# Three attention layers of a graph network in one program, with the setup of their weights in the sweep ahead of them

## The chip, the cores and the metric

One Trainium2 chip; the kernel runs on one core. The metric is the device time of one execution in microseconds (us). TensorE is PE in the profile's rows, VectorE is DVE, ScalarE is ACT, GpSimd is POOL, and SP issues most DMAs. Each engine runs its own list of instructions and waits only on semaphores.

## The reference

A graph of 3125 nodes with 64 features and 53125 edges, sorted by destination. Four layers follow each other, each with a residual and a norm: ten hops of propagation, a weighted sum over neighbours, three attention layers, and three weighted hops with matrices theta.

```python
x = _layernorm(x + _L0_gnn_ref(x, src, dst))
x = _layernorm(x + _L1_gnn_ref(x, edge_index, edge_weight, L1_gnn_eps))
x = _layernorm(x + _L2_gnn_ref(x, edge_index, edge_attr_3, L2_gnn_W_node, L2_gnn_W_e1, L2_gnn_b_e1, L2_gnn_W_e2, L2_gnn_b_e2, L2_gnn_Wa1, L2_gnn_ba1, L2_gnn_Wa2, L2_gnn_ba2, L2_gnn_bias, L2_gnn_ln_g, L2_gnn_ln_b))
x = _layernorm(x + _L3_gnn_ref(x, edge_index, edge_weight, L3_gnn_theta_forward, L3_gnn_theta_backward))
```

The attention layers, which the change is about:

```python
for l in range(3):
    h_in = h
    hx = h @ W_node[l]
    ef = relu(edge_attr @ W_e1[l] + b_e1[l]) @ W_e2[l] + b_e2[l]
    att_in = concatenate([hx[dst], hx[src], edge_attr])
    a = sigmoid(relu(att_in @ Wa1[l] + ba1[l]) @ Wa2[l] + ba2[l])
    out = segment_sum(a * (hx[src] + ef), dst) + bias[l]
    out = _layer_norm(out, ln_g[l], ln_b[l])
    if l < 2: out = relu(out)
    h = out + h_in
```

## The kernel before

Nodes stand in 25 blocks of 128. Edges stand in buckets by (destination block, source block), one tile of 128 edges each, with one further tile per destination block: 26 tiles a block, in seven groups, six of four tiles and one of two.

The program is a chain of parts. Each part is a `Block` with a list for every engine, and all engines meet at its end. `send_and_build` sends the edge records to their buckets by indirect DMAs of POOL, and builds from them, block by block, 0/1 matrices (`hot_rows`), attribute columns and rows of summed weights in DRAM; SP loads a block's records once the chunks of edges that it needs have landed (`chunk_landed`). `hop_layer` does the ten hops. `weighted_layer` is norm 0, the load of epsilon, then one sweep (`row_sweeps`, L2405): SP loads 25 rows of weights of 1600 KB into a ring of ten, VectorE clears the diagonal in each, TensorE multiplies them in pairs, then norm 1.

`attention_by_bucket` (L2914) then loads the records again for `dst_loc`, and runs `layer_weights` (56 small DMAs into `raw`, ten others, and a split into three bf16 parts on VectorE). For each layer follow three parts. `node_parts` (L2628) makes the table of nodes: transposes of h, a product with `W_node`, then per block two products, and the table's split into three bf16 parts, done by ScalarE and VectorE. `edges_by_bucket` (L2707) is the edge loop. `layer_norm` over all 25 blocks at once is the last.

In the edge loop, for a group q of a block: TensorE gathers (`gather`: six bf16 matmuls a tile and one for attributes, into `edge_ps`, a ring of two), VectorE takes the score (`score`: two instructions), ScalarE copies the edge's features and makes the attention (`group`), VectorE makes a 0/1 mask per tile times the attention (`weigh`), and TensorE sums with it (`z`), two groups late (`LAG`). Once a block, TensorE folds (`fold`) and VectorE adds the bias (`take`). Loops over blocks run in pairs, with an index in a register:

```python
def every(engine, body):
    for b in range(2):
        body(b, b)
    with engine.Fori(1, B // 2) as i:
        for r in range(2):
            body(i * 2 + r, r)
    body(B - 1, 0)
```

After the attention come its norm 2, a last layer of three sweeps of rows, thetas, norm 3 and the store.

## Time and profile before

| | us |
|---|---|
| median of 3 runs (lowest to highest) | 3301.4 (3298.03 to 3302.48) |
| the profiled execution | 3300.7 |
| its span | 3299.0 |
| PE busy | 2552.9 (77%) |
| PEld (weight loads) busy | 2251.1 (68%) |
| DVE busy | 2040.6 (62%) |
| ACT busy | 865.7 (26%) |
| POOL busy | 430.2 (13%) |

Busy times are shares of the whole span; which engine sets the pace differs from part to part. The timeline places the parts: edges in and counted up to about 130 us, send and build to about 760, hops to 1351.5, norm 0 and the weighted sweep to 1483, norm 1 to 1496, weights and the first table to 1591, then three layers with their seams to 2939, norm 2 and the last layer to the end. "Granted clock" is the clock that TensorE was given, as a share of 2.4 GHz; 0.50 is 1.2 GHz.

### The profile page before, as it was taken

The numbers are of one execution on the slowest core, as the hardware profiler recorded it, in microseconds if no ns is written. First come the engines' busy times: TensorE is split into PE (matmuls) and PEld (weight loads), VectorE is DVE, ScalarE is ACT, GpSimd is POOL, SyncE is SP. The second block draws the span as 40 slices with busy tenths as digits, with TensorE's granted clock in tenths as the row PEclk, the third lists the DMA queues.
The fourth block names the chain that finished last, engine by engine and source line by source line (L and its number), as shares of the span: only waits on it lengthen the run. The fifth ranks groups of instructions, "written<-read, shape, count | busy, mean of one in ns | idle before, by whom it ended". The sixth has DMA issues, their size and how long they took to land. (4 is left out here: it accounts for less than half of the span.)

```text
span 3299.0 us, 82581 instructions
## 1 busy us (share of the span) xinstructions
PE 2552.9 (77%) x32124; PEld 2251.1 (68%) x32125; DVE 2040.6 (62%) x4786; ACT 865.7 (26%) x2461; POOL 430.2 (13%) x423
## 2 busy tenths in 40 slices
PE   2011688886999999583899995999978999948996
PEld 2011688876999999432799994999966999943444
DVE  6899899995434333214677775777784777770002
ACT  0000588882000000001333332333323333310001
POOL 0177777740000000000000000000000000000000
PEclk9999999998999999895899996999987999979996
DMA  1244466662000000471333321333311333329771
GB/s 46 99 152 152 142 224 225 231 235 80 2 1 2 2 2 2 172 327 33 119 117 136 122 94 45 121 117 117 132 56 71 121 136 119 117 82 429 306 295 59
DMA packets 119320, 415.68 MB, mean 126 GB/s; under 512 B 32503, under 2 KB 57908, under 8 KB 96308
## 3 DMA queue, kind: packets, MB, share of 16 engines
q1 hardware_dynamic: 51796, 322.07, 25.8%
q10 hardware_dynamic: 54000, 89.32, 7.6%
q0 software_dynamic: 13312, 1.30, 0.5%
q8 instruction: 154, 2.52, 0.3%
q14 instruction: 58, 0.48, 0.1%
HBM read 318.82 MB, written 93.79 MB: 125 GB/s over the span
## 5 line engine op out<-in xcount | busy, mean ns | idle before, releaser
L2807 PE MATMUL e_z_ps<-e_weighted_hot,e_edge 128*128 128x128 f32 x3900 | 559.3, 285 | 53.1 <-DVE e_weighted_hot L2891 53.1
L2785 PE MATMUL e_edge_ps<-att_node_parts,e_hot_in 128*128 128x128 bf16 (+1 forms) x5850 | 541.5, 220 | 35.7 <-DMA e_attr_in<-attr_cols 35.7
L2891 DVE TENSOR_SCALAR e_weighted_hot<-iota_free,att_dst_loc,e_attention 128x128 f32<-128x128 f32 x1950 | 542.4, 340 | 0.7 <-ACT e_attention L2852 0.5
L2807 PEld LDWEIGHTS e_z_ps<-e_weighted_hot,e_edge 128*128 128x128 f32 x3900 | 475.6, 191 | 84.0 <-DVE e_weighted_hot L2891 79.8
L2788 PE MATMUL e_edge_ps<-att_node_parts,e_hot_in 128*128 (+1 forms) x5850 | 490.7, 193 | 0.0
L2047 POOL DMA_INDIRECT bucket_slots<-sent_rec,sent_index x416 | 426.3, 1025 | 271.3 <-DVE sent_index L2099 144.9
L2785 PEld LDWEIGHTS e_edge_ps<-att_node_parts,e_hot_in 128*128 128x128 bf16 x5850 | 397.6, 99 | 41.5 <-DMA e_attr_in<-attr_cols 36.3
L2849 ACT COPY e_edge<-e_edge_ps 128x256 f32<-128x256 f32 (+1 forms) x525 | 187.6, 357 | 764.2 <-DVE e_scored L2877 681.2
L2788 PEld LDWEIGHTS e_edge_ps<-att_node_parts,e_hot_in 128*128 128x128 bf16 x5850 | 357.9, 98 | 0.0
L2877 DVE SCALAR_TENSOR_TENSOR e_scored<-e_edge_ps,att_wa 128x256 f32<-128x256 f32 (+1 forms) x525 | 211.5, 403 | 235.7 <-PE e_edge_ps L2792 231.2
L2334 PE MATMUL chip_hop_ps<-fast_parts_even,counts_on_chip 128*128 128x192 bf16 x3125 | 269.2, 250 | 37.1 <-DVE fast_parts_even L2350 28.3
L2334 PEld LDWEIGHTS chip_hop_ps<-fast_parts_even,counts_on_chip 128*128 128x128 bf16 x3125 | 264.4, 100 | 41.9 <-issue 23.4
L2334 PE MATMUL chip_hop_ps<-fast_parts_odd,counts_on_chip 128*128 128x192 bf16 x3125 | 266.1, 249 | 16.5 <-DVE fast_parts_odd L2350 16.5
L2334 PEld LDWEIGHTS chip_hop_ps<-fast_parts_odd,counts_on_chip 128*128 128x128 bf16 x3125 | 263.4, 99 | 18.5 <-DVE fast_parts_odd L2350 17.6
L2380 DVE TENSOR_REDUCE fast_hop_total<-chip_hop_ps 128x320 f32<-128x960 f32 x50 | 57.9, 1158 | 329.8 <-PE chip_hop_ps L2334 329.8
L2882 DVE TENSOR_REDUCE e_logit<-e_scored 128x4 f32<-128x256 f32 (+1 forms) x525 | 210.5, 401 | 46.9
L2475 PE MATMUL by_norm_acc<-by_norm_rows,last_scaled_even 128*64 128x512 f32 (+1 forms) x700 | 151.5, 574 | 66.5 <-DMA by_norm_rows<-weight_rows 65.7
L2850 ACT ACTIVATE e_edge<-e_edge_ps 128x256 f32<-128x256 f32 (+1 forms) x525 | 196.5, 374 | 0.0
L2792 PE MATMUL e_edge_ps<-att_w_attr,e_attr_in 128*128 128x128 bf16 x1950 | 195.9, 220 | 0.0
L2155 DVE TENSOR_TENSOR build_hots<-build_held_ps,build_recs 128x1024 bf16<-128x1024 f32 x150 | 182.4, 1216 | 13.2 <-PE build_weight_ps L2286 13.2
L2286 PE MATMUL build_weight_ps<-build_src_w,build_dst_f 128*128 128x128 f32 x1200 | 181.8, 298 | 6.3 <-ACT build_dst_f L2210 5.4
L1067 ACT ACTIVATE fast_norm_root<-fast_norm_var 128x25 f32<-128x25 f32 x4 | 0.9, 224 | 631.9 <-DVE fast_norm_var L1085 631.9
(273 smaller groups left out, 3205.9 us busy)
## 6 DMA issues: line engine op xcount, KB each, us to landing
e_hot_in<-hot_rows SPq DMA_DIRECT2D x75, 1664.0 KB, 6.5
by_norm_rows<-weight_rows SPq DMA_DIRECT2D x57, 1600.0 KB, 19.7
by_weight_rows<-weight_rows SPq DMA_DIRECT2D x25, 1600.0 KB, 29.3
hot_rows<-build_hot_out ACTq DMA_DIRECT2D x150, 256.0 KB
weight_rows<-build_w_out ACTq DMA_DIRECT2D x150, 256.0 KB
send_keys<-key_rows SPq DMA_DIRECT2D x16, 1664.0 KB
e_attr_in<-attr_cols SPq DMA_DIRECT2D x75, 224.0 KB, 7.0
bucket_slots<-sent_rec,sent_index POOLq DMA_INDIRECT x416
```

What stands on the lines that cost most here:

```text
L2047: nc.gpsimd.indirect_dma_start(out=g.bucket_slots[:, :], out_offset=bass.IndirectOffsetOnAxis(ap=g.index[:, c:c + 1], axis=0), in_=g.rec[: ...
L2155: nc.vector.tensor_tensor(hots_at(b, q)[:, :, 0:n, :], iota.unsqueeze(1).unsqueeze(1).broadcast_to([P, 2, n, P]), tiles[:, :, 0:2].rearran ...
L2334: mm = nc.tensor.matmul(ps[:, place(m + (p + q) % 2 * 8)], counts[:, q * G + m, k * P:(k + 1) * P], parts[p][:, k, :, :].rearrange("p t d ...
L2785: nc.tensor.matmul(place[:, D:3 * D], hot_at(r, 0, j), of_src(k), start=(t % 2 == 0 and k == 0), stop=False, skip_group_check=True)
L2788: mm = nc.tensor.matmul(place[:, D:2 * D], hot_at(r, 1, j), g.node_parts[:, bass.ds(b, 1), k, 0:D].rearrange("p o c -> p (o c)"), start=Fa ...
L2792: mm = nc.tensor.matmul(edge_ps[:, s, t, 0:2 * D], attr_in[:, r, q * P:(q + 1) * P], g.w_attr[:, t, l, :], start=False, stop=(t % 2 == 1), ...
L2807: mm = nc.tensor.matmul(z_ps[:, r, 0:P], edge[:, g_ring, t, :], weighted[:, g_ring, t, :], start=(q == 0 and t == 0), stop=(4 * q + t == J ...
L2849: nc.scalar.copy(edge[:, g_ring, 0:k, 0:D], edge_ps[:, s, 0:k, 2 * D:3 * D])
L2850: nc.scalar.activation(edge[:, g_ring, 0:k, D:2 * D], edge_ps[:, s, 0:k, 0:D], ACT.Relu).then_inc(edge_done, 1)
L2877: nc.vector.scalar_tensor_tensor(out=scored[:, s, 0:k, :], in0=edge_ps[:, s, 0:k, D:2 * D], scalar=0.0, in1=g.wa2[:, l, :].unsqueeze(1).br ...
L2882: nc.vector.tensor_reduce(logit[:, g_ring, 0:k], scored[:, s, 0:k, :], AX.X, ALU.add).then_inc(scored_done, 1)
L2891: ins = nc.vector.tensor_scalar(weighted[:, g_ring, t, :], g.iota_free[:, :], g.dst_loc[:, bass.ds(tile, 1)], att[:, g_ring, t:t + 1], ALU ...
```

## The change

Three things move.

1. **The setup.** `layer_weights`, norm 0 and the load of epsilon are no longer parts of their own. `row_sweeps` takes an object `first` with hooks: its DMAs stand on ScalarE's queue at the start of the sweep's part, norm 0 on VectorE's list there, the weights' split between the clearing of rows 5 and 6, and TensorE multiplies `W_node` with the attention weights once per layer (so the table of a block is one product of 192 columns). The ring has nine rows.
2. **The layers.** The three layers are one part. The first table is made at its start, by pairs of blocks. In the loop of layer l, for the pair of blocks before: VectorE normalises in three pieces (`norm`, parts 0 to 2), POOL refines the inverse root by three Newton rounds (`root`), TensorE turns the new h and makes the table of layer l + 1, ScalarE copies it out, POOL splits it (`split`) into the other half of `node_parts`.
3. **The send** reports landed chunks of 13 tiles instead of 26.

```diff
-            def landed(q):
-                pool.wait_ge(sent[q % 2], (q // 2 + 1) * 16 * C2)
+            def landed(k):
+                pool.wait_ge(sent[k % 2], (k // 2 + 1) * 16 * CH)
...
-                    if j == 5 and q:
-                        landed(q - 1)
+                    if c % CH == 5 and c >= CH:
+                        landed(c // CH - 1)
...
         @block.tensor
         def _(pe):
+            if first:
+                first.turn_weights(pe, acc[:, 7, :])
+                pe.wait_ge(first.x_ready, 1)
...
+                    if first and i == 4:
+                        first.multiply_weights(pe, acc[:, 7, :])
...
         @block.scalar
         def _(act):
+            if first:
+                first.loads(act)
+                first.take_root(act)
...
+            if first:
+                first.vector(dve, acc[:, 7, :])
             for p in range(NP):
                 if clear_diagonal:
                     for i, (_, _, b, s, turn) in enumerate(steps[p * B:(p + 1) * B]):
+                        if first and i == 6:
+                            first.more_vector(dve, acc[:, 7, :])
...
-        row_sweeps(nc, g, S, "by_weight", [g.x], neighbours, 10, clear_diagonal=True)
+        row_sweeps(nc, g, S, "by_weight", [g.x], neighbours, 9, clear_diagonal=True, first=first)
```

The hooks. `load` (lower case, a lambda) stands nine times where lines are left out, for the other tensors; the loops make the 56 raw loads. `vector` holds norm 0 with the instructions of `layer_norm`, `more_vector` the split of `layer_weights`:

```python
def loads(self, act):
    nc, g, w, raw, L = self.nc, self.g, self.g.lw, self.raw, self.S.layers
    act.dma_start(self.eps1[:, :], g.eps1_in[:].unsqueeze(0).broadcast_to([P, 1])).then_inc(self.eps_in, 16)
    act.dma_start(w.table[0:D, :, 2 * D:3 * D], g.W_node.rearrange("l c d -> c l d")).then_inc(self.node_in, 16)
    load = lambda out, src: act.dma_start(out, src).then_inc(self.other_in, 16)
    ...
    act.dma_start(self.recs[:, :, :].rearrange("p t f -> p (t f)"),
                  g.bucket_slots[:, :].rearrange("(p t) f -> p (t f)", p=P)).then_inc(self.recs_in, 16)
    act.wait_ge(self.zeroed, 1)
    for j in range(4):
        for cols, of, bias in ((slice(0, D), g.W_e1, g.b_e1), (slice(D, P), g.Wa1[:, 2 * D:2 * D + 3, :], g.ba1)):
            act.dma_start(raw[32 * j:32 * j + 3, :, cols], bias.unsqueeze(0).broadcast_to([3, L, D])).then_inc(self.raw_in, 16)
            for c in range(6):
                at = 32 * j + 3 + 3 * c
                act.dma_start(raw[at:at + 3, :, cols], of.rearrange("l e d -> e l d")).then_inc(self.raw_in, 16)

def take_root(self, act):
    act.wait_ge(self.var_ready, 1)
    self.nc.scalar.activation(self.root[:, :], self.var[:, :], ACT.Sqrt).then_inc(self.root_ready, 1)

def multiply_weights(self, pe, bank):
    pe.wait_ge(self.node_copied, 1)
    pe.wait_ge(self.other_in, 16 * 9)
    for l in range(self.S.layers):
        mm = self.nc.tensor.matmul(bank[0:D, l * 2 * D:(l + 1) * 2 * D], self.node_t[:, l, :], self.g.lw.att[:, l, :],
                                   start=(l == 0), stop=(l == self.S.layers - 1), skip_group_check=True)
    mm.then_inc(self.tables, 1)
```

The edge loop of the new part, VectorE (Fori's index i runs over pairs of blocks; `norm` takes a pair's number, and its parts have 3, 5 and 4 instructions), then POOL (`after` is a wait):

```python
def norm(l, p, part):
    ...
    if part == 0:
        dve.wait_ge(out_taken, l * B + (B if k == 1 else 2 * p + 2))
        nc.vector.tensor_reduce(m, of, AX.X, ALU.add).then_inc(normal, 1)
        ...
        nc.vector.tensor_tensor(n, of, spread(m, D), ALU.subtract).then_inc(normal, 1)
    elif part == 1:
        dve.wait_ge(normal, at + 3)
        nc.vector.tensor_tensor(sq, n, n, ALU.mult).then_inc(normal, 1)
        ...
        nc.vector.tensor_scalar(i.bitcast(I32), i.bitcast(I32), -1, 0x5f3759df, ALU.mult, ALU.add).then_inc(normal, 1)
    else:
        to = some(h, p, k)
        dve.wait_ge(rooted, l * PAIRS + p + 1)
        nc.vector.tensor_tensor(n, n, spread(i, D), ALU.mult).then_inc(normal, 1)
        ...

def body(l, b, r, turn, i):
    fixed = isinstance(b, int)
    before = None if fixed and l == 0 and b == 0 else (l - 1, B - 1) if fixed and b == 0 else (l, b - 1)
    for q in range(Q):
        if q == 0:
            if fixed and b == 0 and l > 0:
                norm(l - 1, PAIRS - 2, 2)
            elif not fixed and r == (l + 1) % 2:
                norm(l, i - 1, 2)
        score(l, b, r, q)
        if q:
            weigh(l, b, r, q - 1)
        elif before:
            weigh(*before, 1 - r, Q - 1)
        if q == LAG + 2 and before:
            take(*before)
            if fixed and b == 0:
                for part in range(3):
                    norm(l - 1, PAIRS - 1, part)
        if q in (LAG + 2, LAG + 3) and (not fixed and r == l % 2 or fixed and b == B - 1):
            norm(l, i - 1, q - LAG - 2)

def root(l, p):
    v, y, t = var[:, 0:size(p)], inv[:, 0:size(p)], newton[:, 0:size(p)]
    at = (l * PAIRS + p) * 4 * NEWTON
    after(normal, (l * PAIRS + p) * NS + 8)
    for k in range(NEWTON):
        if k:
            after(refined, at + 4 * k)
        nc.gpsimd.tensor_tensor(t, y, y, ALU.mult).then_inc(refined, 1)
        after(refined, at + 4 * k + 1)
        nc.gpsimd.tensor_tensor(t, t, v, ALU.mult).then_inc(refined, 1)
        after(refined, at + 4 * k + 2)
        nc.gpsimd.tensor_scalar(t, t, -0.5, 1.5, ALU.mult, ALU.add).then_inc(refined, 1)
        after(refined, at + 4 * k + 3)
        nc.gpsimd.tensor_tensor(y, y, t, ALU.mult).then_inc(refined, 1)
    after(refined, at + 4 * NEWTON)
    pool.sem_inc(rooted, 1)

def split(l, p):
    ...
    after(h_ready, l * PAIRS + p + 1)
    nc.gpsimd.tensor_copy(some(h, p, k), h_pair[:, 0:k, :]).then_inc(h_kept, 1)
    after(tabled_sb, n + 1)
    nc.gpsimd.tensor_copy(part(0), table[:, 0, 0:k, :]).then_inc(lower, 1)
    after(lower, at + 1)
    nc.gpsimd.tensor_tensor(left[:, 0, 0:k, :], table[:, 0, 0:k, :], part(0), ALU.subtract).then_inc(lower, 1)
    after(lower, at + 2)
    nc.gpsimd.tensor_copy(part(1), left[:, 0, 0:k, :]).then_inc(lower, 1)
    after(lower, at + 3)
    nc.gpsimd.tensor_tensor(part(2), left[:, 0, 0:k, :], part(1), ALU.subtract).then_inc(lower, 1)
    ...
```

On TensorE, `turn_later` (waits for `h_ready`) stands after group 1 of the second block of a pair and `tables_later` after group 2. The first block of a new layer waits, per group q, for `parts_done` of 2q + 2 pairs, and before its last group TensorE turns and multiplies the last block's h.

Three places in the order of instructions (names: line, operation, tile written <- tiles read).

ScalarE at the start of the weighted sweep, before: the root of norm 0, then the sweep's copies.

```order
L866 ACTIVATE root<-clipped 128x75
L851 UNCONDITIONAL_BRANCH
L1064 UNCONDITIONAL_BRANCH
L1067 ACTIVATE fast_norm_root<-fast_norm_var 128x25
L1051 UNCONDITIONAL_BRANCH
L2496 UNCONDITIONAL_BRANCH
L2503 COPY by_weight_both<-by_weight_acc 128x128
L2503 COPY by_weight_both<-by_weight_acc 128x512 x6
```

Now, from the last of the twelve first loads on: the first of the raw loads.

```order
L2588 DMA att_bias<-in_L_gnn_bias_dram 128x192
L2588 DMA att_ln_g<-in_L_gnn_ln_g_dram 128x192
L2588 DMA att_ln_b<-in_L_gnn_ln_b_dram 128x192
L2597 DMA setup_recs<-bucket_slots 128x3900
L2602 DMA setup_raw<-in_L_gnn_b_e_dram 3x3x64
L2605 DMA setup_raw<-in_L_gnn_W_e_dram 3x3x64 x6
```

And the end of that list:

```order
L2602 DMA setup_raw<-in_L_gnn_ba_dram 3x3x64
L2605 DMA setup_raw<-in_L_gnn_Wa_dram 3x3x64 x6
L2609 ACTIVATE setup_root<-setup_var 128x25
L2513 COPY by_weight_both<-by_weight_acc 128x128
L2513 COPY by_weight_both<-by_weight_acc 128x512 x6
```

Between the root's wait for the variance and the start of the part now stand 68 DMAs, the 56 raw ones in four rounds of fourteen.

VectorE in the edge loop, from the last group of a pair's first block into the second block, before: masks, the score of the short group, masks, the score of group 0.

```order
L2877 SCALAR_TENSOR_TENSOR e_scored<-e_edge_ps,att_wa 128x128
L2882 TENSOR_REDUCE e_logit<-e_scored 128x2
L2891 ISA
L2891 TENSOR_SCALAR e_weighted_hot<-iota_free,att_dst_loc,e_attention 128x128
```

Now, part 1 of the norm ahead of the score of the short group:

```order
L3082 TENSOR_TENSOR e_squares<-e_normed 128x128
L3083 REGISTER_ALU
L3084 TENSOR_REDUCE e_var<-e_squares 128x2
L3085 REGISTER_ALU
L3086 TENSOR_SCALAR e_var<-e_var 128x2
L3087 REGISTER_ALU
L3088 TENSOR_SCALAR e_inv<-e_var 128x2
L3089 REGISTER_ALU
L3090 TENSOR_SCALAR e_inv<-e_inv 128x2
L3043 REGISTER_ALU
L3045 SCALAR_TENSOR_TENSOR e_scored<-e_edge_ps,att_wa 128x128
L3050 TENSOR_REDUCE e_logit<-e_scored 128x2
```

and four masks later part 2, which waits for POOL, ahead of the score of group 0:

```order
L3094 TENSOR_TENSOR e_normed<-e_normed,e_inv 128x128
L3095 REGISTER_ALU
L3096 TENSOR_TENSOR e_normed<-e_normed,att_ln_g 128x128
L3098 REGISTER_ALU
L3099 TENSOR_TENSOR e_normed<-e_normed,att_ln_b 128x128
L3103 REGISTER_ALU
L3104 REGISTER_ALU
L3104 SCALAR_TENSOR_TENSOR e_h_pair<-e_normed,att_h 128x128
L3043 ISA
L30 REGISTER_ALU
L3045 SCALAR_TENSOR_TENSOR e_scored<-e_edge_ps,att_wa 128x256
```

TensorE after group 1 of the second block, now; before, the next gather followed the summing matmuls at once.

```order
L2837 MATMUL e_edge_ps<-att_w_attr,e_attr_in 128x128 x4
L2851 MATMUL e_z_ps<-e_weighted_hot,e_edge 128x128 x2
L2874 REGISTER_ALU
L2862 MATMUL e_node_ps<-ident,e_h_pair 64x128 x2
L30 REGISTER_ALU
L2831 MATMUL e_edge_ps<-e_node_parts,e_hot_in 128x128 x3
```

The two transposes, and one group later the two products of the table, stand between the groups.

## Rows read from the trace of the kernel before

**Rows 1.** Stretches: start:end, length, busy of each engine, PEclk, DMA share, GB/s.

```profile
1380.00:1460.00 80.00, 63.66 (x296) 24.16 (x294) 6.08 (x21) 0.00 (x0) 0.00 (x0) 0.94 1.01 426
1496.00:1504.00 8.00, 0.00 (x0) 0.00 (x0) 0.42 (x1) 0.00 (x0) 0.00 (x0) 0.50 0.68 250
1504.00:1533.00 29.00, 0.00 (x0) 0.00 (x0) 10.61 (x33) 0.00 (x0) 0.00 (x0) 0.50 0.11 25
1533.00:1582.00 49.00, 42.37 (x139) 27.98 (x139) 22.43 (x29) 16.95 (x39) 0.00 (x0) 0.60 0.00 1
1591.00:1985.00 394.00, 375.94 (x5900) 363.56 (x5900) 306.15 (x1025) 147.62 (x551) 0.00 (x0) 1.00 0.32 116
```

**Rows 2.** Timeline, norm 0 to the sweep's start: start, us, engine, line, idle before.

```profile
1351.83 1.82 DVE L2528 TENSOR_TENSOR hop_hs<-hop_hs,fast_x 128x1600 f32<-128x1600 f32 x1 [0.32 <-PEq L2295]
...
1361.54 0.23 ACT L1067 ACTIVATE fast_norm_root<-fast_norm_var 128x25 f32<-128x25 f32 x1 [587.50 <-DVE fast_norm_var L1085]
...
1366.99 0.15 DVE L2539 TENSOR_SCALAR fast_one_plus_eps<-fast_one_plus_eps 128x1 f32<-128x1 f32 x1 [3.02 <-DMA fast_one_plus_eps<-in_L_gnn_eps_dram]
1367.40 5.98 SPq L2455 DMA_DIRECT2D by_weight_rows<-weight_rows  x10
...
1378.68 2.37 PE L2475 MATMUL by_weight_acc<-by_weight_rows,fast_x 128*64 128x128 f32 x7 [29.84 <-DVE by_weight_rows L2514]
```

**Rows 3.** Timeline of VectorE at the end of the weighted sweep.

```profile
1467.42 0.29 DVE L2514 TENSOR_TENSOR by_weight_rows<-by_weight_rows,off_diagonal 128x128 f32<-128x128 f32 x1 [3.52 <-DMA by_weight_rows<-weight_rows]
...
1482.62 0.48 DVE L2542 SCALAR_TENSOR_TENSOR hop_hs<-fast_x,fast_one_plus_eps,by_weight_acc 128x256 f32<-128x256 f32 x1 [0.41 <-PE by_weight_acc L2492]
```

**Rows 4.** Timeline of SP, the setup's DMA issues.

```profile
1496.07 0.32 SPq L2937 DMA_DIRECT2D att_recs<-bucket_slots  x1
1505.15 0.28 SPq L2573 DMA_DIRECT2D setup_raw<-in_L_gnn_b_e_dram  x1
...
1523.01 0.74 SPq L2577 DMA_DIRECT2D att_w_node<-in_L_gnn_W_node_dram  x1
...
1528.30 0.43 SPq L2577 DMA_DIRECT2D att_ln_b<-in_L_gnn_ln_b_dram  x1
```

**Rows 5.** Groups of instructions in the first table, 1533 to 1583: count | busy, mean ns | idle before.

```profile
L2673 PE MATMUL n_table_ps<-att_w_att,n_hx_turned 64*128 64x128 f32 x50 | 18.6, 470 | 0.0
```

**Rows 6.** Timeline: first gathers of layers 0 and 1, end of layer 0's norm.

```profile
1590.96 0.50 PE L2785 MATMUL e_edge_ps<-att_node_parts,e_hot_in 128*128 128x128 bf16 x3 [12.23 <-DMA e_attr_in<-attr_cols]
...
1984.86 0.23 DVE L2897 TENSOR_TENSOR att_sums<-e_out_ps,att_bias 128x64 f32<-128x64 f32 x1 [1.97 <-PE e_out_ps L2814]
...
1999.44 1.82 DVE L2954 SCALAR_TENSOR_TENSOR att_h<-att_normed,att_h 128x1600 f32<-128x1600 f32 x1
...
2059.47 0.50 PE L2785 MATMUL e_edge_ps<-att_node_parts,e_hot_in 128*128 128x128 bf16 x3 [12.17 <-DMA e_attr_in<-attr_cols]
```

**Rows 7.** Edge loop of layer 0: two block loads; waits in 1620 to 1960; groups in 1600 to 1980.

```profile
1699.80 0.34 SPq L2764 DMA_DIRECT2D e_hot_in<-hot_rows  x1
...
1731.03 0.34 SPq L2764 DMA_DIRECT2D e_hot_in<-hot_rows  x1
...
DVE e_scored L2877 <- PE e_edge_ps L2792: 57.6, 88, 1.1
...
PE e_z_ps L2807 <- DVE e_weighted_hot L2891: 14.6, 44, 0.4
...
L2807 PE MATMUL e_z_ps<-e_weighted_hot,e_edge 128*128 128x128 f32 x1272 | 182.5, 285 | 15.8 <-DVE e_weighted_hot L2891 15.8
L2891 DVE TENSOR_SCALAR e_weighted_hot<-iota_free,att_dst_loc,e_attention 128x128 f32<-128x128 f32 x634 | 176.4, 340 | 0.0
...
L2882 DVE TENSOR_REDUCE e_logit<-e_scored 128x2 f32<-128x128 f32 x24 | 6.9, 286 | 0.8
```

**Rows 8.** Groups of instructions of POOL in the whole span.

```profile
L2047 POOL DMA_INDIRECT bucket_slots<-sent_rec,sent_index x416 | 426.3, 1025 | 271.3 <-DVE sent_index L2099 144.9 <-issue 125.2 <-DMA bucket_slots<-sent_rec,sent_index 1.2
...
L194 POOL IOTA iota_part<- 128x1 f32 x1 | 0.1, 127 | 0.0
```

More of the change, by code:

```diff
@@ L2759, in _, with later_parts, load @@
+        def later_parts(l, p):
+            return 0, (l + 1) * PAIRS + p
         @block.sync
         def _(sp):
-            def load(b, r):
-                since(sp, read, (b - 1))
-                half = b // 2 if isinstance(b, int) else None
+            def load(l, b, r, turn, i):
+                since(sp, read, l * B + b - 1)
                 sp.dma_start(hot_in[:, r, :], g.hot_rows[bass.ds(b, 1)].rearrange("o p c -> (o p) c")).then_inc(landed[r], 16)
                 sp.dma_start(attr_in[:, r, :], g.attr_cols[bass.ds(b, 1)].rearrange("o p c -> (o p) c")).then_inc(landed[r], 16)
-            every(sp, load)
+            for l in range(L):
+                layer(sp, l, load)
@@ L2816, in body, with fold, turn_h @@
-            def body(b, r):
-                turn = b // 2 if isinstance(b, int) else None
-                if turn is None:
-                    turn = body.turn
+            def fold(l, b, r):
+                pe.wait_ge(z_taken, l * B + b + 1)
+                since(pe, out_taken, l * B + b)
+                nc.tensor.matmul(out_ps[:, 0:D], z_sb[:, r, :], w.sum[:, l, :], start=True, stop=True).then_inc(out_done, 1)
+            def turn_h(of, p, at):
+                for m in range(size(p)):
+                    mm = nc.tensor.transpose(at[0:D, m * P:(m + 1) * P], of[:, m, :], g.ident[:, :])
+                mm.then_inc(turned, 1)
@@ new lines, in _ @@
+            pe.wait_ge(ones, 1)
+            for p in range(PAIRS + 1):
+                if p < PAIRS:
+                    since(pe, turned_sb, p - 1)
+                    turn_h(g.x[:, 2 * p:2 * p + size(p), :], p, z_ps[:, p % 2, :])
+                if p:
+                    pe.wait_ge(turned_sb, p)
+                    since(pe, tabled_sb, p - 2)
+                    tables(0, p - 1, (p - 1) % 2, (node_ps, out_ps)[(p - 1) % 2])
+            for l in range(L):
+                layer(pe, l, body)
@@ L2899, in body, with take @@
[L2899 to L2911 removed]
+            def take(l, b):
+                dve.wait_ge(out_done, l * B + b + 1)
+                nc.vector.tensor_tensor(node(sums, b), out_ps[:, 0:D], w.bias[:, l, :], ALU.add).then_inc(out_taken, 1)
@@ new lines, in _ @@
+            nc.vector.memset(h_t[D:D + 1, :, :], 1.0).then_inc(ones, 1)
+            for p in range(PAIRS):
+                k = size(p)
+                part = lambda x: some(node_parts[:, 0, :, x, :], p, k)
+                dve.wait_ge(high, p + 1)
+                nc.vector.tensor_tensor(left[:, p % 2, 0:k, :], table[:, p % 2, 0:k, :], part(0), ALU.subtract).then_inc(lower, 1)
+                dve.wait_ge(lower, p * 2 + 1)
+                nc.vector.tensor_copy(part(1), left[:, p % 2, 0:k, :]).then_inc(lower, 1)
+                dve.wait_ge(lower, p * 2 + 2)
+                nc.vector.tensor_tensor(part(2), left[:, p % 2, 0:k, :], part(1), ALU.subtract).then_inc(parts_done, 1)
```

668 lines of the change are left out of this document (365 added, 303 removed).

## The prediction

> **What bounds the kernel now.** I read the busy digits of the page, then the stretches, then the timeline at each seam, then the waits inside the edge loop. The stretches [rows 1] show two kinds of time. Inside a layer's edge loop TensorE is busy 375.9 of 394 us at a granted clock of 1.00 (2.4 GHz), VectorE 306: TensorE sets the pace. Between the loops it is idle or slow: the table stretch has a granted clock of 0.60, near the 1.2 GHz level. In the first weighted sweep the DMA engines are full (1.01 from 1380 to 1460): the row loads set that pace. The change works on the seams and pays in the loop.
>
> **An edit that costs nothing.** The send reports its chunks in halves. The records that wait for them are loaded a block ahead, and the build of the block before hides the load: among VectorE's waits there is none for those records. 0 us; without that cover a load would come half a chunk earlier at best, and POOL's 16 further waits would be in front of it.
>
> **Norm 0 and the first sweep.** Before, the norm takes VectorE from 1351.83, its root comes at 1361.54, x is ready near 1363.9, and only after the epsilon load are rows issued, at 1367.40; TensorE starts at 1378.68 [rows 2]. The last row is cleared at 1467.42, so the 25 loads take 100.0 us, and the sweep ends 15.7 us later, at 1483.1 [rows 3]. Now the rows are issued as soon as the hops end, near 1352. Three things eat into these 15.4 us:
> - The root stands on ScalarE behind all 68 DMA issues. SP needed 17.86 us for the 56 small ones and 5.7 for ten others [rows 4]; with 0.35 each for records and epsilon, ScalarE comes to the root at 1352 + 24.3 = 1376.3. The root, a reciprocal and a product as wide as the norm's first (1.82) follow: x is ready near 1378.7. TensorE starts where it started before.
> - The moved loads share full DMA engines. By their stretches [rows 1] the records are 0.68 x 8 = 5.4 and the rest 0.11 x 29 = 3.2 us of all engines' time; together 8.6 before the last row lands: 1352 + 100 + 8.6 = 1460.6.
> - VectorE does the weight split before it clears row 6. Its inputs are issued by 1376.3, and the whole setup kept VectorE busy 10.6 us in its stretch [rows 1], so row 6 is clear near 1393. Until then TensorE has the first pairs of rows and the small products; at most a few us are lost, and regained, since VectorE's clears now find their rows landed. Nine buffers instead of ten hold what lands before TensorE frees the first.
> The end is 1460.6 + 15.7 = 1476.3: a gain of 7. Bounds: 15 (loads free) and -20 (setup exposed).
>
> The full DMA engines mean that what is added is paid for. The Trainium skill (DMA: Bandwidth & Descriptors, Arbitration) says that each engine goes round between its queues packet by packet, which favours small loads over big rows: by that the setup lands early and the price stays what I took.
>
> **Setup and first table.** From 1496.07 (norm 1 done) to the first gather at 1590.96 are 94.9 us [rows 4, 6]: records 8, weights 29, memset and table 49, hot rows 8.5. Records and weights are gone, and the hot rows are asked for at the start of the program, under the table. The table remains, by 13 pairs. TensorE filled 42 of its 49 us, at the slow clock; a pass of 128 columns had a mean of 470 ns [rows 5]. I price the one 192-column product that replaces two at 2 x 0.47 = 0.94 and a transpose at 0.3: 2.5 us a pair, more than ScalarE needed (16.95 us for 25 blocks, 1.4 a pair). 13 x 2.5 + 5 to fill and drain = 37.5: a gain of 57. Bounds: TensorE at the fast clock, 21 (gain 74); no better than the old 49 (gain 46).
>
> **The seams between layers.** From one first gather to the next are 2059.47 - 1590.96 = 468.5 us [rows 6]; 25 blocks at 15.615 (half of 31.23 [rows 7]) are 390.4. Each seam costs 78.1: norm 16.2 (last sum 1985.1, last norm step ends at 2001.3), the rest memset, table and hot rows. Now only the last block's chain remains: sum, norm 1.6, root 3, affine 1.2, turn, copy, table and copy 2.5, split 2: 10 to 12 us, against which TensorE has two groups, 4.7 us. I charge 8 a seam: 2 x 70.1 = 140. Bounds 5 and 14.
> After layer 2 a norm of one block, 5.7 us with its root, replaces 16.2: gain 10.5.
>
> **What the loop pays, per pair of blocks (31.23 us).** TensorE, in layers 0 and 1: two transposes and two 192-column products. A pass of 128 f32 columns takes 182.5/1272 = 0.14 us there [rows 7], so 4 x 0.21 + 2 x 0.14 = 1.1. VectorE: 12 operations, 8 of 128 columns at 0.29 [rows 7], 4 of 2 columns at 0.15 [rows 2], 0.04 between: 3.4. ScalarE's two copies are covered (busy 148 of 394). VectorE has room: it waits for TensorE 57.6 us in 340, 5.3 a pair, while TensorE waits for it 14.6, 1.3 a pair [rows 7]. But the twelve come in bursts of 0.8, 1.2 and 1.2 us, and a group leaves about 0.4.
> Before the third burst stands a wait: VectorE stops ahead of `score` of the second block until POOL has done 12 dependent steps. Queued behind it are the score, ScalarE's copies of that group, then TensorE. VectorE's own work in between is 2 x 0.29 + 4 x 0.28 plus gaps, 1.9 us. No row shows arithmetic on POOL. Below, 12 x 0.13 (an iota of one column), above 12 x 1.02 (an indirect DMA) [rows 8]: 1.5 to 12.3 us. I take the low row, since the steps have one or two columns, and double it for the handover: 12 x 0.25 = 3.0, a wait of 1.1, in all three layers. POOL's split, off VectorE's path, is 2.2 (at VectorE's rate, 1.82 for 1600 columns) to 5.1 (1.02 each); I take 3.7.
> VectorE comes to 24.5 + 3.4 + 1.1 = 29.0, TensorE to 31.23 + 1.1 = 32.3. TensorE stays the bound; I add 1.1 for bursts that it cannot ride out: 2.2 a pair in layers 0 and 1, 1.0 in layer 2, over 12.5 pairs 27.5 + 27.5 + 12.5 = 67.5 us lost. Bounds: 0 (all covered), and 10.7, 10.7 and 4.5 a pair (all in line, the split at 5.1), 324.
>
> The masks, TENSOR_SCALAR, are VectorE's largest group in the loop, 176.4 us in 380 [rows 7]. The Trainium skill (SBUF — State Buffer, Who interferes with whom) says that a VectorE instruction in a two-port mode, which tensor_scalar can enter, and a GpSimd instruction exclude each other for their whole length. It speaks against this change, and would make rival B the likely case; no row of before can show it, with POOL idle in the loop. I rank it lower, as POOL works about 7 us in 31 and VectorE has 2 left after its new work.
>
> **The sum.** Against the profiled execution (3300.7 us, span 3299.0): -7 - 57 - 140 - 10.5 + 67.5 = -147: 3153.7. The median of the runs is 0.7 higher. I predict 3154.
>
> **Rivals.**
> A. The loop's work is nearly free, 0.5 us a pair: 19 instead of 67.5 lost, 3105. For: VectorE's waits of 5.3. Against: TensorE, at 95%, has no room of its own. Chance 0.14.
> B. POOL's work and VectorE's masks hold each other up: 29.0 + 3.7 = 32.7 on VectorE, past TensorE's 32.3, and in bursts: 4.5 us a pair in layers 0 and 1, 2 in layer 2, 137 lost: 3223. Chance 0.15.
> C. The setup is not covered: VectorE waits for the small loads, TensorE starves, and the sweep ends 20 us later than before instead of 7 earlier: 3181. Against: the inputs are issued before TensorE starts. Chance 0.12.
> D. Slower than before, by the root on POOL. Without the loop's price the change gives 214.5 us, over 37.5 pairs 5.7 each. If a POOL step costs what an indirect DMA did, 1.02, VectorE waits 12.3 - 1.9 = 10.4 in each pair; its room absorbs about 3, the loop grows by 7.4 a pair, 278 us: 3364. It decides from about 0.9 a step. Against: the smallest POOL row is 0.13. Chance 0.06.
> That the norm would not move beside the loop is excluded: in the order it stands between score and masks of running blocks.
>
> **How the numbers follow.** The forecast has 0.53. The range, 3100 to 3232, takes in A, B and C with the bounds of table and seams; D and the tails are out. A measurement here tells 0.2% (6.6 us) from no change. Faster 0.93, same 0.01, slower 0.06.
>
> **What would show it.** Norm 0's root near 1376 and the sweep's first matmul near 1379. First gather near 1527. From one layer's first gather to the next 426 us, with about 8 us of TensorE idle before the new layer's last group. Pairs of blocks 33.4 us apart in layers 0 and 1 and 32.2 in layer 2; VectorE waiting for POOL about 1 us, once a pair. A wait above 5 us there, pairs above 37 apart, or a sweep that ends after 1490 proves me wrong.

## The result, and the profile after

The changed kernel takes 3379.3 us (median of 4 runs, 3377.4 to 3387.4) against 3299.7 us before (4 runs, 3297.9 to 3302.5): a ratio of 1.0246, 95% interval 1.0231 to 1.0261. It is slower by 79.6 us where 146 us less were predicted, and lies outside the range. The profiled execution took 3387.4 us, its span is 3382.3 us. Single executions of one kernel lie up to some 10 us apart, so small differences are read from distances inside a trace and not from the totals.

The seams first, since they were to bring the gain. Timelines of SP, TensorE and VectorE in the changed kernel: the attention program's first load, its first gather, the loads of block 2 in each of the three layers, and the start of the norm that follows the attention.

```profile
1520.12 0.33 SPq L2807 DMA_DIRECT2D e_hot_in<-hot_rows  x1
...
1542.70 0.53 PE L2831 MATMUL e_edge_ps<-e_node_parts,e_hot_in 128*128 128x128 bf16 x3
...
1558.21 0.35 SPq L2807 DMA_DIRECT2D e_hot_in<-hot_rows  x1
...
2057.07 0.34 SPq L2807 DMA_DIRECT2D e_hot_in<-hot_rows  x1
...
2555.41 0.34 SPq L2807 DMA_DIRECT2D e_hot_in<-hot_rows  x1
...
3024.40 1.82 DVE L3159 TENSOR_TENSOR att_h<-att_h,fast_x 128x1600 f32<-128x1600 f32 x1 [0.53 <-PEq L2721]
```

From the end of norm 1 (VectorE's norm behind the sweep) to the first gather there were 94.9 us [rows 4, 6], now there are 1542.7 - 1520.1 = 22.6. But a layer, 468.5 us before [rows 6], takes 498.9 (2057.07 - 1558.21) and 498.3. The loss is inside the layers. Block loads of the edge loop, on SP:

```profile
1629.54 0.34 SPq L2807 DMA_DIRECT2D e_hot_in<-hot_rows  x1
...
1652.58 0.33 SPq L2807 DMA_DIRECT2D e_hot_in<-hot_rows  x1
...
1668.30 0.34 SPq L2807 DMA_DIRECT2D e_hot_in<-hot_rows  x1
...
1692.38 0.33 SPq L2807 DMA_DIRECT2D e_hot_in<-hot_rows  x1
...
1708.10 0.34 SPq L2807 DMA_DIRECT2D e_hot_in<-hot_rows  x1
...
```

Loads stood 15.6 us apart before (a pair 31.23 [rows 7]). Now every second distance is still 15.7, and the other, in which a pair is normed, is 23.0 or 24.1: a pair takes 39.2 us on the mean, 38.0 in layer 2. What happens there, on VectorE (last step of part 1, masks, the four steps of part 2, the next score) and on TensorE:

```profile
1670.06 0.17 DVE L3090 TENSOR_SCALAR e_inv<-e_inv 128x2 int32<-128x2 int32 x1
...
1670.76 1.11 DVE L3058 TENSOR_SCALAR e_weighted_hot<-iota_free,att_dst_loc,e_attention 128x128 f32<-128x128 f32 x4
1675.11 0.29 DVE L3094 TENSOR_TENSOR e_normed<-e_normed,e_inv 128x128 f32<-128x128 f32 x1 [3.24 <-POOLq L3006]
...
1676.26 0.29 DVE L3104 SCALAR_TENSOR_TENSOR e_h_pair<-e_normed,att_h 128x128 f32<-128x128 f32 x1 [0.21 <-DVE e_normed L3099]
1676.79 0.42 DVE L3045 SCALAR_TENSOR_TENSOR e_scored<-e_edge_ps,att_wa 128x256 f32<-128x256 f32 x1 [0.23 <-DVE e_h_pair L3104]
...
1678.32 1.22 PE L2851 MATMUL e_z_ps<-e_weighted_hot,e_edge 128*128 128x128 f32 x4 [4.00 <-DVE e_weighted_hot L3058]
...
```

VectorE hands the first guess to GpSimd at 1670.2 and takes the root at 1675.1: 4.9 us. It has work for 1.6 of them and waits 3.24. Then come part 2, the score and only then the masks for which TensorE has waited 4.00 us. The same moment by stretches (busy time of PE, PEld, DVE, ACT and POOL, then PEclk, DMA share, GB/s):

```profile
1671.00:1675.00 4.00, 2.95 (x49) 2.59 (x45) 0.87 (x4) 0.18 (x1) 2.05 (x10) 1.00 0.90 365
1675.00:1677.00 2.00, 0.00 (x0) 0.00 (x0) 1.38 (x5) 0.00 (x0) 0.18 (x1) 0.95 0.01 4
1677.00:1679.00 2.00, 0.68 (x3) 0.68 (x4) 1.76 (x6) 1.14 (x5) 0.10 (x1) 0.50 0.00 0
1679.00:1683.00 4.00, 4.00 (x37) 3.87 (x37) 1.69 (x7) 1.03 (x5) 0.00 (x0) 0.50 0.00 0
1683.00:1684.00 1.00, 1.00 (x8) 1.00 (x7) 1.00 (x4) 0.88 (x4) 0.00 (x0) 0.68 0.00 0
1684.00:1686.00 2.00, 2.00 (x35) 1.94 (x34) 0.45 (x3) 0.48 (x1) 0.51 (x1) 1.00 0.00 0
...
1660.00:1960.00 300.00, 250.83 (x3623) 240.48 (x3621) 209.70 (x716) 95.22 (x350) 42.06 (x133) 0.93 0.26 97
```

PEclk, the third value from the right, is TensorE's granted clock: 1.00, 0.95, 0.50, 0.50, 0.68, 1.00, and 0.93 over the last, long stretch. After the idle time TensorE works some 5.3 us at 0.50, its 1.2 GHz level (from 1678.3 until about 1683.6, by the share of 0.68 in the slice from 1683 to 1684). Before, it was 1.00 in the loop [rows 1]. GpSimd's own groups (count | busy, mean ns | idle before) say what a step costs:

```profile
L3004 POOL TENSOR_TENSOR e_inv<-e_inv,e_newton 128x2 f32<-128x2 f32 (+1 forms) x117 | 26.9, 230 | 21.4 <-POOL e_newton L3002 21.4
L3002 POOL TENSOR_SCALAR e_newton<-e_newton 128x2 f32<-128x2 f32 (+1 forms) x117 | 23.5, 201 | 23.6 <-POOL e_newton L3000 23.6
L3018 POOL TENSOR_TENSOR e_left<-e_table,e_node_parts 128x384 f32<-128x384 f32 (+1 forms) x26 | 23.1, 889 | 5.0 <-POOL e_node_parts L3016 5.0
```

A step of two columns is 0.20 to 0.23 us, and another 0.18 to 0.20 pass before the next one that depends on it (21.4/117, 23.6/117): 0.39 together, 4.7 us for twelve.

The second surprise is the sweep. ScalarE's queue, VectorE and TensorE:

```profile
1358.96 0.37 ACTq L2586 DMA_DIRECT2D setup_one_plus_eps<-in_L_gnn_eps_dram  x1
...
1365.37 0.34 ACTq L2588 DMA_DIRECT2D att_bias<-in_L_gnn_bias_dram  x1
1365.75 5.72 ACTq L2588 DMA_DIRECT2D att_ln_g<-in_L_gnn_ln_g_dram  x1
1371.50 3.55 ACTq L2588 DMA_DIRECT2D att_ln_b<-in_L_gnn_ln_b_dram  x1
...
1415.88 0.23 ACT L2609 ACTIVATE setup_root<-setup_var 128x25 f32<-128x25 f32 x1 [636.73 <-issue]
...
1416.13 0.32 DVE L2643 RECIPROCAL setup_inv<-setup_root 128x25 f32<-128x25 f32 x1 [46.52 <-ACT setup_root L2609]
...
1419.31 3.26 PE L2480 MATMUL by_weight_acc<-by_weight_rows,fast_x 128*64 128x128 f32 x10 [45.56 <-DVE by_weight_rows L2528]
...
1493.01 0.29 DVE L2528 TENSOR_TENSOR by_weight_rows<-by_weight_rows,off_diagonal 128x128 f32<-128x128 f32 x1 [3.52 <-DMA by_weight_rows<-weight_rows]
```

The first nine issues took ScalarE 0.34 to 1.27 us each. The tenth took 5.72, and the next three (the last small one, the records and the first raw load) 3.55 to 3.57 each, near the 3.84 us in which a row of 1.6 MB comes in. The six behind them took 1.8 on the mean, and from 1404 on, with the DMA engines mostly idle, it was 0.3 each again. The root comes 57 us after the first issue, not 24. By then the nine rows of the ring have landed and wait for x, and the DMA engines stand mostly idle (their share is the second value from the right, 0.98 from 1360 to 1400):

```profile
1400.00:1419.00 19.00, 0.00 (x0) 0.00 (x0) 2.80 (x6) 0.23 (x1) 0.00 (x0) 0.50 0.28 101
```

The account of +83.3 us between the two spans: last step of the hops +7.2 (1358.2 against 1351.0), sweep and norm 1 +16.9 (161.9 against 145.1 us from there to the attention's first load), setup and first table -72.3, layers 0 and 1 +60.0, layer 2 +72.9, the rest -1.4. In each of layers 0 and 1, 11 looped pairs at +8.0 make +87.7; what is left to the +60.0 is -57.7 for each of the two seams. In layer 2 the pairs make 11 x 6.8 = +74.7, and -1.8 is left for its end.

### The profile page after: what moved, and what is told of

The parts are those of the page before. It is cut to its first block and busy times, and to the rows that moved or that the text cites. A ratio compares the mean times of both kernels' runs of the same rounds, so it can differ in the third digit from the quotient of the medians.

```text
span 3382.3 us, 85178 instructions
## 1 busy us (share of the span) xinstructions
PE 2551.0 (75%) x31941; PEld 2279.1 (67%) x31942; DVE 2064.6 (61%) x5176; ACT 846.7 (25%) x2428; POOL 607.6 (18%) x1022
## 5 line engine op out<-in xcount | busy, mean ns | idle before, releaser
L2851 PE MATMUL e_z_ps<-e_weighted_hot,e_edge 128*128 128x128 f32 x3900 | 592.8, 296 | 225.3 <-DVE e_weighted_hot L3058 224.6
L2851 PEld LDWEIGHTS e_z_ps<-e_weighted_hot,e_edge 128*128 128x128 f32 x3900 | 504.0, 201 | 263.7 <-DVE e_weighted_hot L3058 257.2
L2831 PE MATMUL e_edge_ps<-e_node_parts,e_hot_in 128*128 128x128 bf16 (+1 forms) x5850 | 568.7, 226 | 5.9 <-POOLq L3024 5.9
L2834 PE MATMUL e_edge_ps<-e_node_parts,e_hot_in 128*128 (+1 forms) x5850 | 504.9, 197 | 0.0
L2831 PEld LDWEIGHTS e_edge_ps<-e_node_parts,e_hot_in 128*128 128x128 bf16 x5850 | 413.3, 102 | 16.2 <-POOLq L3024 6.9
L2834 PEld LDWEIGHTS e_edge_ps<-e_node_parts,e_hot_in 128*128 128x128 bf16 x5850 | 373.2, 101 | 0.0
L2334 PEld LDWEIGHTS chip_hop_ps<-fast_parts_even,counts_on_chip 128*128 128x128 bf16 x3125 | 262.9, 99 | 43.1 <-issue 26.3
L2998 POOL TENSOR_TENSOR e_newton<-e_inv 128x2 f32<-128x2 f32 (+1 forms) x117 | 22.8, 195 | 1003.0 <-DVE e_inv L3090 989.0
```

Source lines behind the costliest of these rows:

```text
L2334: mm = nc.tensor.matmul(ps[:, place(m + (p + q) % 2 * 8)], counts[:, q * G + m, k * P:(k + 1) * P], parts[p][:, k, :, :].rearrange("p t d ...
L2831: nc.tensor.matmul(place[:, D:3 * D], hot_at(r, 0, j), of(j if j < B else b, k, slice(D, 3 * D)), start=(t % 2 == 0 and k == 0), stop=Fals ...
L2834: nc.tensor.matmul(place[:, D:2 * D], hot_at(r, 1, j), of(b, k, slice(0, D)), start=False, stop=False, skip_group_check=True)
L2851: mm = nc.tensor.matmul(z_ps[:, r, 0:P], edge[:, q, t, :], weighted[:, q, t, :], start=(q == 0 and t == 0), stop=(4 * q + t == J - 1))
```

## The experiments

After this profile, theory W said: VectorE's wait for GpSimd's root, and the idle time of TensorE that it makes, is the loss in the loop. The rivals were VectorE's and TensorE's own new work (O, P), and GpSimd's work slowing VectorE's (L). For the sweep, theory Q: small loads issued under full DMA engines stall, and what stands behind them waits. Medians of the kernel before on the chips used were 3301.6 to 3303.0 us.

**The consumer two groups later** (label norm_later). Part 2 before group 2, transposes and tables after groups 3 and 4:

```
-                    if q == 0:
-                        if fixed and b == 0 and l > 0:
-                            norm(l - 1, PAIRS - 2, 2)
-                        elif not fixed and r == (l + 1) % 2:
-                            norm(l, i - 1, 2)
+                    if q == 0 and fixed and b == 0 and l > 0:
+                        norm(l - 1, PAIRS - 2, 2)
+                    if q == 2 and not fixed and r == (l + 1) % 2:
+                        norm(l, i - 1, 2)
```

> Theory W (VectorE waits for GpSimd's root: 12 dependent steps of some 0.38 us, 4.7 us, against one group and a half of VectorE's own work; the wait starves TensorE, whose granted clock then falls): two groups later, some 4.9 us, the root is done when VectorE comes for it. VectorE's wait on GpSimd goes from 3.2 us to under 0.3 per pair, TensorE's waits for the masks from 6.2 to about 1.5 to 2, no stretch at clock 0.5 to 0.6 in the loop, a pair of 33 to 34 us in place of 39.2: about 3190 us, 3170 to 3225. Rival O (VectorE's own 13 norm steps and TensorE's own transposes and tables are what costs): only the wait goes, a pair of about 36, 3275 us. Rival L (GpSimd's work slows VectorE wherever it stands): 3340 or more.

Measured: 3246.7 us, ratio 0.983 (0.981 to 0.985). VectorE has no wait for GpSimd left in the loop and the clock stays at 1.00, but a pair takes 35.1 us (34.0 in layer 2), not 33 to 34, and TensorE still waits 4.1 us a pair for masks. The total lies above the 3170 to 3225 of theory W. Of the 8.0 us that a pair had lost 4.1 came back with the wait and the clock's fall gone, as W said; the rest stayed with the added work, for which O stands.

**One Newton round** (one_round).

```
-    NS, NEWTON = 9, 3
+    NS, NEWTON = 9, 1
```

> It computes the root with one Newton round in place of three, so 4 dependent GpSimd steps in place of 12; part 2 of the norm stays at the head of the block. Theory W: the root takes some 1.6 us in place of 4.7, VectorE's wait falls from 3.2 to about 0.2 us per pair; with the idle of TensorE down by as much its clock holds, another 1.5: a pair of 34.5 to 35.5, about 3225 us (3205 to 3260). If the clock falls all the same: a pair of 36, 3275. Rival O: as there, no better than 3275. Rival L: the eight tiny steps that are gone are 1.6 us of GpSimd's busy time of 11, so under 20 us in all.

Measured: 3200.9 us, ratio 0.968 (0.966 to 0.970). A pair 34.26, in layer 2 33.39. It is 178 us less for 39 roots, 4.6 each, though the wait shrank by 3.0: more comes back than the wait, and a little more than expected (3205 to 3260). Two block loads a pair apart, VectorE's wait for the root, and the stretch from 1660 to 1960:

```profile
1638.67 0.33 SPq L2807 DMA_DIRECT2D e_hot_in<-hot_rows  x1
...
1672.93 0.33 SPq L2807 DMA_DIRECT2D e_hot_in<-hot_rows  x1
...
DVE e_normed L3094 <- POOLq L3006: 1.7, 8, 0.2
...
1660.00:1960.00 300.00, 272.63 (x4206) 261.98 (x4204) 241.54 (x820) 110.27 (x408) 35.10 (x77) 1.00 0.30 111
```

**Six rounds** (six_rounds), the same line with 6.

> The changed kernel with six Newton rounds in place of three, 12 more dependent GpSimd steps of some 0.38 us, so 4.6 us more from VectorE's first guess to the root, 39 times. Theory W: VectorE's wait per pair goes from 3.2 to 7.8 us and every microsecond of it comes out at the end: a pair of 43.5 to 45, 3379 + 39 x 4.6 = 3558 us, up to 3600 if TensorE's clock stays low for longer. Rival (the wait is partly hidden by what TensorE has queued): under 3520.

Measured: 3571.1 us, 191.8 more than with three, 4.9 for each of 39 roots; a pair 44.3 (43.1 in layer 2). The wait is 7.8 each time, and the granted clock over the loop 0.88:

```profile
DVE e_normed L3094 <- POOLq L3006: 54.5, 7, 7.8
...
1660.00:1960.00 300.00, 224.84 (x3198) 215.64 (x3196) 184.96 (x631) 83.75 (x308) 53.17 (x201) 0.88 0.24 87
```

**TensorE kept busy during the wait** (kept_busy): products that nobody reads, in the pair's second block.

```
+                    if q == 1 and not fixed and r == (l + 1) % 2:
+                        for _ in range(12):
+                            nc.tensor.matmul(node_ps[:, 384:512], g.ident[:, :], g.ident[:, :], start=True, stop=True)
```

> The changed kernel, whose wait for the root stays as it is; TensorE multiplies the identity by itself 12 times into an unused part of a bank in the 4.0 us in which it idles once a pair (12 full f32 products of 0.29 us are 3.5 us). In the changed kernel its granted clock falls to 0.50 in the idle time and comes back some 6 us after the next product. Theory C (the clock falls because TensorE idles, and that is worth 2 to 2.5 us a pair beyond the wait itself): the clock stays at 1.00 in the loop, a pair of 36.7 to 37.3 in place of 39.2, over 34 pairs 65 to 85 us less: 3305 us, 3293 to 3318. Rival (the clock has nothing to do with it, or the products are in the way): 3379 or more.

Measured: 3321.5 us, ratio 1.006 (1.005 to 1.007), 57.8 less than the changed kernel although it does more. The pair is 37.3 (36.4 in layer 2); the total is somewhat short of the expected 65 to 85, and 3.5 us above the range. VectorE waits for the root as long as ever, and the clock stays:

```profile
1639.65 0.33 SPq L2807 DMA_DIRECT2D e_hot_in<-hot_rows  x1
...
1676.94 0.33 SPq L2807 DMA_DIRECT2D e_hot_in<-hot_rows  x1
...
DVE e_normed L3097 <- POOLq L3009: 25.8, 8, 3.2
...
1660.00:1960.00 300.00, 271.97 (x4051) 261.96 (x4049) 220.89 (x752) 99.31 (x368) 45.31 (x141) 1.00 0.29 105
```

So of a pair's 8.0 us the clock's fall is 1.9, shown apart from the wait.

**GpSimd's wide steps left out** (no_lower_parts); GpSimd sets these parts of the second table to zero once, ahead of its loop. The twelve small steps of the root stay.

```
-                nc.gpsimd.tensor_tensor(left[:, 0, 0:k, :], table[:, 0, 0:k, :], part(0), ALU.subtract).then_inc(lower, 1)
...
-                nc.gpsimd.tensor_tensor(part(2), left[:, 0, 0:k, :], part(1), ALU.subtract).then_inc(lower, 1)
+                pool.sem_inc(lower, 3)
```

> It leaves out the second and third of the three bf16 parts of the next node tables (layers 1 and 2 use their first part only): GpSimd's steps of 0.89, 0.49 and 0.89 us per pair are gone, and nothing else. Theory W: no change of the pairs (39.2 and 38.0), only shorter waits for the last parts at the two layer starts: 0 to 10 us less, 3370 to 3380. Rival L (GpSimd's wide steps hold up VectorE's): a pair shorter by 0.5 to 2 us, 11 to 45 us less besides.

Measured: 3385.0 us (3376.6 to 3388.2), no gain. The pairs are 39.2 us apart as before, and the masks have a mean of 341 ns in place of 344 (340 before, with GpSimd idle). L falls for the wide steps. What is left to the small ones is 344 against 340 ns in the changed kernel, 0.2 us over the 52 masks of a pair.

**Norm steps spread over nine groups** (spread_steps). The norm becomes twelve single steps; body takes them by a table (before the score, and after the masks), and TensorE's transposes and tables stand after groups 5 and 6 in place of 1 and 2:

```
+            FRONT = ({5: (1, 2), 6: (4,)}, {0: (6, 7), 3: (8,), 4: (10,)})
+            END = ({4: (0,), 5: (3,), 6: (5,)}, {3: (9,), 4: (11,)})
...
+                    if not fixed:
+                        for j in FRONT[(l + r) % 2].get(q, ()):
+                            norm_step(l, i - 1, j)
```

> VectorE's 12 norm steps are taken one or two at a time between the masks and the scores of nine groups (mean at group 4 of the even block, first guess at group 0 of the odd one, part 2 from group 3 to 4), TensorE's transposes and tables at groups 5 and 6. Theory G (what is left of the loss after the root's wait is gone is VectorE's own 3.0 us per pair, paid because it comes in bursts of 1.5 us on an engine that TensorE leads by less; one step of 0.29 fits the 0.38 us that VectorE idles per group): a pair of 32 to 32.6 in layers 0 and 1 and 31.5 to 32 in layer 2, against 35.1 and 34.0 in the kernel with part 2 two groups later: about 3160 us, 3145 to 3185. Rival P (VectorE's time is paid wherever it stands): 34.3 and 33.4, the pairs of the kernel with one Newton round: 3225 us.

Measured: 3185.6 us, ratio 0.964 (0.963 to 0.966): faster than before. A pair is 33.08 us (32.43 in layer 2), 0.5 more than theory G said and 1.2 less than P. The bursts had been paid besides the wait, and the gaps between the groups take part of the single steps. TensorE waits 2.3 us a pair for masks, against 1.3 before [rows 7].

```profile
1636.20 0.33 SPq L2807 DMA_DIRECT2D e_hot_in<-hot_rows  x1
...
1669.29 0.33 SPq L2807 DMA_DIRECT2D e_hot_in<-hot_rows  x1
```

**The half chunks alone** (chunks_alone), the diff's edits of the send in the kernel before.

> The kernel before with one part of the change, the landing of the sorted records counted by half chunks. The trace of the changed kernel has the features' load 5.0 us later (771.4 against 766.4) and the hops' end 7.2 us later. If this edit is the reason: 3304 to 3307 us. If it is a difference between executions: 3300, within 2.

Measured: 3301.0 us against 3303.0, ratio 0.999 (0.998 to 1.000). The edit costs nothing. That the hops ended 7.2 us later belongs to the execution: in other kernels with the same code ahead of the sweep, its first row was issued anywhere from 1347.6 to 1359.9.

**The root ahead of the loads** (setup_late).

```
+                first.take_root(act)
                 first.loads(act)
-                first.take_root(act)
...
-                    if first and i == 4:
+                    if first and i == 12:
...
-                        if first and i == 6:
+                        if first and i == 18:
```

> ScalarE takes the root of norm 0 ahead of its 68 setup loads; what needs the loads comes later in the sweep (TensorE's table product before row 12, VectorE's splits before row 18). Theory Q (the loads that ScalarE issues while the row loads fill the DMA engines take 3.5 us and more each, and the root stood behind them): root at 12 us after the end of the hops in place of 57.7, first product of the sweep some 16 in place of 61 us after it, rows no longer held up by a full ring, last row cleared 117 to 120 us after the hops' end in place of 134.8: 15 to 18 us less, 3363 us. Rival B (the loads' bytes and not their place in the queue hold up the rows): 5 us less or nothing, 3375. Rival S (the loads now end so late that the splits hold up the rows after row 18): last row at 130 or more, no gain.

Measured: 3387.3 us, ratio 1.025 (1.024 to 1.027): no gain. The root was early, and the wait had moved, as rival S said: VectorE stood 27.1 us ahead of row 18's clear, with the ring behind it full, until the last raw weights came in. The last row was then clear some 123 us after the first row's issue, earlier than the 130 or more of S, but TensorE had the last seven rows still to do.

```profile
1367.23 0.23 ACT L2609 ACTIVATE setup_root<-setup_var 128x25 f32<-128x25 f32 x1 [590.44 <-DVE setup_var L2641]
...
1471.52 0.36 DVE L2678 CAST setup_split<-setup_raw 128x384 bf16<-128x384 f32 x1 [27.14 <-DMA setup_raw<-in_L_gnn_Wa_dram]
```

**Fewer loads** (few_loads): 11 small loads, root, then records and 32 raw loads in place of 56.

```
-                for c in range(6):
-                    at = 32 * j + 3 + 3 * c
-                    act.dma_start(raw[at:at + 3, :, cols], of.rearrange("l e d -> e l d")).then_inc(self.raw_in, 16)
+                for l in range(L):
+                    act.dma_start(raw[32 * j + 3:32 * j + 21, l, cols],
+                                  of[l].unsqueeze(0).broadcast_to([6, 3, D])).then_inc(self.raw_in, 16)
```

> ScalarE issues the 11 small loads that are needed early, then takes the root, then the records and the raw weights in 32 DMAs in place of 56; the splits and table products come before rows 18 and 12 of the sweep. Theory Q with what the first attempt showed (there the root came 11 us after the hops' end, and the last raw weights only landed when the rows had ended, so that VectorE waited 27.1 us for them before row 18): root at 11 to 12 us, first product at 15 to 20, raw weights landed by 85 us, last row cleared 117 to 122 us after the hops' end in place of 134.8: 13 to 18 us less, 3364 us. Rival S (the raw weights still land behind the rows): no gain, 3380 or more.

Measured: 3380.9 us, ratio 1.024 (1.023 to 1.026). Again S. The last raw load was issued by 1436.5 and used at 1464.0, after a wait of 22.9 us, in which the rows in the ring came in with it.

**Both, first form** (both): spread_steps and few_loads.

> Both of the above in one kernel. If both theories hold: 3145 us (3128 to 3170), the gains adding up, faster than the kernel before by 4 to 5 per cent. If P and S: 3225 or more.

Measured: 3186.9 us, ratio 0.965 (0.964 to 0.966): nothing beyond the spread steps, as few_loads by itself says.

**The splits behind the last row** (splits_last): as few_loads, but what needs the raw weights moved out of the rows' way.

```
+                if first:
+                    first.last_vector(dve)
                 for n, c in enumerate(chunk_orders[p]):
                     dve.wait_ge(folded, p * NC + n + 1)
```

> As the kernel with few loads, but VectorE splits the raw weights only after the last row is cleared, where it idles some 8 us for TensorE's folds; the records, the masks and the table product stay before row 18. Theory Q, last form (nothing that the rows wait for waits for a load that stands behind the rows): rows come every 3.85 us without a break, last row cleared 116 to 121 us after the first row's issue less 8, that is 13 to 18 us earlier than in the changed kernel against the first row's issue (134.1 there), attention begins 144 to 149 us after that issue in place of 161.2: 3363 us, 3358 to 3368. Rival B (the loads' bytes take the rows' time): 5 us or nothing.

Measured: 3358.7 us, ratio 1.017 (1.015 to 1.018), 20.6 less than the changed kernel, inside the expected range.

```profile
1355.05 81.37 SPq L2455 DMA_DIRECT2D by_weight_rows<-weight_rows  x25
...
1465.25 0.29 DVE L2529 TENSOR_TENSOR by_weight_rows<-by_weight_rows,off_diagonal 128x128 f32<-128x128 f32 x1 [3.52 <-DMA by_weight_rows<-weight_rows]
1465.59 0.36 DVE L2698 CAST setup_split<-setup_raw 128x384 bf16<-128x384 f32 x1
...
1473.61 0.28 DVE L2721 SCALAR_TENSOR_TENSOR hop_hs<-fast_x,setup_one_plus_eps,by_weight_acc 128x64 f32<-128x64 f32 x1 [2.00 <-PE by_weight_acc L2499]
...
1492.36 0.33 SPq L2824 DMA_DIRECT2D e_hot_in<-hot_rows  x1
```

The last row is clear 110.2 us after the first row's issue (134.1 in the changed kernel), the attention's first load follows 137.3 us after it (161.2), where 144 to 149 were expected. The splits, 6.0 us, fit into the 8 us in which VectorE has to wait for TensorE's folds: 2.00 of these are left.

**Both, second form** (both2): spread_steps and splits_last.

> That sweep with the spread norm steps (3185.6 us by themselves). The two places have nothing to do with each other: 3169 us, 3163 to 3175.

Measured: 3159.5 us (3156.6 to 3167.9), ratio 0.957 (0.955 to 0.958). It lies below the expected 3163 to 3175: the two gains are 193.7 and 20.6 alone and 219.8 together, 5.5 more than their sum, which no run explains. This kernel is 142 us faster than the kernel before and 220 faster than the changed one.

## Why the prediction was wrong

- **The seams and the table** were of the right kind. First table and setup gave 72 us, not 57: the first gather comes 22.6 us after the program's start, where 37.5 were charged. A seam gave 58, not 70: it costs 20, not 8. Each has two roots in line (part 2 for blocks 22 and 23, all three parts for block 24), and VectorE waits 4.7 us for the last of them. In the second seam TensorE then waits 6.4 us for the last block's h and 3.0 for GpSimd's split. The end of layer 2 gave 1.8 us, where 10.5 were forecast.
- **What the loop pays** is the step that failed: 2.2 and 1.0 us a pair were predicted, 8.0 and 6.8 came, 250 us in place of 67. The runs take it apart, in layers 0 and 1 (layer 2 in brackets). Spread out, the added work brings a pair from 31.23 to 33.08, that is 1.85 (1.2), near the 2.2 (1.0) that was charged for everything. Taken in bursts it costs another 1.2 (1.0): one_round against spread_steps. The wait costs 3.0 (3.0): kept_busy against one_round. The clock costs 1.9 (1.6): the changed kernel against kept_busy. As kept_busy has its extra products to do besides, 1.9 may be a little low and 3.0 a little high. The share of the bursts hangs on where they stand: norm_later, also without a wait and with the clock at 1.00, takes 35.1, 0.9 more than one_round, and no run says why.
- Two terms in that step were mis-sized. The root was priced at 12 x 0.25 = 3.0 us by doubling the one tiny row of GpSimd [rows 8]; a dependent step is 0.39. With it the wait became 3.2, not 1.1. And VectorE's waits for TensorE, 5.3 us a pair [rows 7], were taken as room. They are 88 gaps of 0.65 us on the mean and at most 1.1; a stall of 3 us in one place fits none of them. Of the 3.2 us some 3.0 came out as a longer pair, and six_rounds shows that beyond this point nothing at all is absorbed: 4.9 us lost for each 4.7 added.
- One mechanism was missing altogether: TensorE's clock. Before, TensorE's longest wait for masks was 0.4 us [rows 7] and the clock stood at 1.00; the change made one idle stretch of 4.00 us per pair, and 5.3 us of work at the lower level follow. The prediction had no term for it.
- **Norm 0 and the sweep**: -7 was predicted, +17 came. The steps that failed are "SP needed 17.86 us for the 56 small ones", taken from a queue with idle DMA engines, and "TensorE starts where it started before". With full engines the issues stalled, the root came at 57 us instead of 24, and the ring ran full. TensorE's first product came at 1419.3, not near 1379.
- **Arbitration.** The Trainium skill (DMA: Bandwidth & Descriptors, Arbitration) says that an engine goes round between its queues by packets. The prediction concluded from it that small loads get through between big rows. The runs do not bear this conclusion out for a load's whole time: four issues in a row took 3.55 to 5.72 us each, and in few_loads and setup_late the last small loads came in 23 to 27 us after VectorE asked for them.
- **Port.** The prediction weighed as rival B what the Trainium skill (SBUF — State Buffer, Who interferes with whom) says: a VectorE instruction in a two-port mode and a GpSimd instruction exclude each other. B's price, 4.5 us a pair, is not there: without GpSimd's wide steps the pairs stay at 39.2 and the masks go from 344 to 341 ns. Whether the masks ran in such a mode, no run shows.
- **The rivals.** D had the right sign and half of the mechanism, the wait for the root, with a chance of 0.06. It put the point from which the root decides at 0.9 us a step; the kernel was slower at 0.39 already. D too let VectorE's room absorb 3 us, and had no term for the clock or the bursts. C's end (the sweep ends later) came true, by the issue queue and not by VectorE's wait for the loads; in setup_late and few_loads it was that wait. The half chunks cost nothing, as said. The tests named beforehand (wait above 5 us, pairs above 37, sweep end after 1490) caught two of three: the wait was 3.2 and sufficed.
